# Down-projection ranks: plain float32 on half columns in place of three rounded passes

## The edit

The ranks of the down-projection are computed in plain float32, without a high and a low part. `la` is one float32 copy of the transposed weights, in four buffers. The two groups of 256 tokens become four tiles of 128 tokens (four sequences, 64 ranks); tile 0 and 2 use rank rows 0 to 63, tile 1 and 3 rows 64 to 127 (the other half of the array's columns and of PSUM's partitions). VectorE adds the two halves of rows in two instructions of 64 partitions. TensorE waits for `fact_done` before the ranks, and for `fal_done` before the down products.

```diff
-        la_hi = sb("la_hi", [P, 2, GPC * P], F32R)
-        la_lo = sb("la_lo", [P, 2, GPC * P], F32R)
+        la = sb("la", [P, 4, GPC * P])
...
             def transpose_la(u, slot, chunk_loads):
 
                 pe.wait_ge(ld_lw[slot], 16 * GPC * chunk_loads)
-                wait(pe, lal_done, u)
+                wait(pe, lac_done, u)
...
             def down_ranks(u, j):
 
-                pe.wait_ge(fal_done, u + 1)
-                pe.wait_ge(lal_done, u + 1)
-                wait(pe, td_acc, u)
-                for g in range(GPC):
-                    mm = three(pe, bank_g[:, col(g, GT)], la_hi[:, j % 2, col(g)], la_lo[:, j % 2, col(g)],
-                               fa_hi[:, col(g, GT)], fa_lo[:, col(g, GT)], True, True)
-                mm.then_inc(td_done, 1)
+                pe.wait_ge(fact_done, u + 1)
+                pe.wait_ge(lac_done, u + 1)
+                wait(pe, td_acc, 2 * u)
+
+                for tile in range(TPC):
+                    t = tile % 2
+                    mm = pe.matmul(bank_g[t * P // 2:(t + 1) * P // 2, col(tile)], la[:, j % 4, col(tile, P // 2)],
+                                   ft[:, col(tile)], start=True, stop=True)
+                    if tile >= TPC - 2:
+                        mm.then_inc(td_done, 1)
...
                 def downs():
+                    pe.wait_ge(fal_done, u)
...
                 act.wait_ge(la_done, u + 1)
-                act.activation(la_hi[:, slot, :], bank_v[:, 0:GPC * P], ACT.Copy).then_inc(lah_done, 1)
+                act.activation(la[:, la_slot, :], bank_v[:, 0:GPC * P], ACT.Copy).then_inc(lac_done, 1)
...
-                dve.wait_ge(lah_done, u + 1)
-                dve.tensor_tensor(la_lo[:, slot, :], bank_v[:, 0:GPC * P],
-                                  la_hi[:, slot, :].bitcast(F32), ALU.subtract).then_inc(lal_done, 1)
...
             def add_td(u, c):
-                dve.wait_ge(td_done, u + 1)
-                dve.tensor_tensor(td[:, ck(c)], td[:, ck(c)], bank_g[:, :], ALU.add).then_inc(td_acc, 1)
+                dve.wait_ge(td_done, 2 * u + 2)
+                for t in range(2):
+                    rows = slice(t * P // 2, (t + 1) * P // 2)
+                    at = td[rows, ck(c)].rearrange("p (g t n) -> p g t n", g=GPC, t=2)[:, :, t, :]
+                    src = bank_g[rows, :].rearrange("p (g t n) -> p g t n", g=GPC, t=2)[:, :, t, :]
+                    dve.tensor_tensor(at, at, src, ALU.add).then_inc(td_acc, 1)
```

More of the change, by code:

```diff
@@ L348, in build @@
         ld_lw = [sem(f"ld_lw{p}") for p in range(2)]
-        lbh_done, lbl_done, lah_done, lal_done = sem("lbh_done"), sem("lbl_done"), sem("lah_done"), sem("lal_done")
+        lbh_done, lbl_done, lac_done = sem("lbh_done"), sem("lbl_done"), sem("lac_done")
         la_done, td_done, td_acc = sem("la_done"), sem("td_done"), sem("td_acc")
@@ L976, in bdown @@
                     mm.then_inc(bd_done, 1)
-            pe.wait_ge(lal_done, FUNITS)
+            pe.wait_ge(lac_done, FUNITS)
             pe.wait_ge(fg_sil, FUNITS)
@@ L1250, in ranks_hi, with lora_hi @@
                 act.activation(rk_hi[:, :, ck(c)], rk[:, :, ck(c)], ACT.Copy).then_inc(rk_hi_done, 1)
-            def lora_hi(u, slot, slot_loads):
+            def lora_hi(u, slot, slot_loads, la_slot):
                 act.wait_ge(ld_lw[slot], 16 * GPC * slot_loads)
@@ L1270, in funit @@
                 if not (isinstance(i, int) and u == FUNITS - 1):
-                    lora_hi(u + 1, (j + 1) % 2, 4 * i + (j + 1) // 2 + 1)
+                    lora_hi(u + 1, (j + 1) % 2, 4 * i + (j + 1) // 2 + 1, (j + 1) % 4)
                 act.wait_ge(fact_done, u + 1)
@@ L1283, in _ @@
             copy_at(3)
-            lora_hi(0, 0, 1)
+            lora_hi(0, 0, 1, 0)
             ranks_hi(0)
@@ L1727, in mask_td @@
             def mask_td(c):
-                dve.wait_ge(td_acc, FUNITS - NC + c + 1)
+                dve.wait_ge(td_acc, 2 * (FUNITS - NC + c + 1))
                 at = td[:, ck(c)].rearrange("p (g b s) -> p g b s", g=GPC, s=SEQ)
```

## The computation

```python
def lora_add(base, inp, A, B):
    Ab = A[layer_idx][lora_indices]
    Bb = B[layer_idx][lora_indices]
    t = jnp.einsum('bri,bni->bnr', Ab, inp)
    return base + jnp.einsum('bor,bnr->bno', Bb, t) * SCALE
gate = lora_add(jnp.einsum('bnh,fh->bnf', x, W_gate), x, A_gate, B_gate)
up = lora_add(jnp.einsum('bnh,fh->bnf', x, W_up), x, A_up, B_up)
act = jax.nn.silu(gate) * up
down = lora_add(jnp.einsum('bnf,hf->bnh', act, W_down), act, A_down, B_down)
```

## Where the time went without the edit

| what | value |
|---|---|
| time, median of 3 runs | 2397.47 us (2397.2 to 2398.46) |
| the profiled execution, its own time | 2397.66 us |
| span of the profile | 2395.9 us |
| TensorE busy | 2363.7 us (99%) |
| VectorE busy | 1438.3 us (60%) |
| ScalarE busy | 1127.1 us (47%) |
| mean granted TensorE clock | 0.998 |
| chain that ended last, TensorE's share | 92% |

### One profiled run, no edit

The page is one execution under the profiler, slowest core; times in us unless marked ns, Lnnn a source line. Parts: engine busy times, 40 slices in busy tenths (PEclk is TensorE's granted clock), DMA queues, the critical chain, the costliest instruction groups (busy, mean ns, idle before and its releaser), DMA issues.

```text
span 2395.9 us, 41459 instructions
## 1 busy us (share of the span) xinstructions
PE 2363.7 (99%) x16350; PEld 2002.2 (84%) x16350; DVE 1438.3 (60%) x2051; ACT 1127.1 (47%) x1921; POOL 733.9 (31%) x797
## 2 busy tenths in 40 slices
PE   8999999999999999999999999999999999999998
PEld 6888888888888887788888888888887888888887
DVE  5556555656555567756565556565556656555558
ACT  5645555555545455645455555555554322222224
POOL 5323232333323232323232323333234421111111
PEclk9999999999999999999999999999999999999999
DMA  3211111111211121311111111112114121121122
GB/s 134 89 38 61 50 47 48 47 56 39 74 49 47 47 73 56 123 42 56 38 58 54 47 47 47 56 39 70 52 39 166 55 75 57 52 62 52 52 71 79
DMA packets 98216, 146.39 MB, mean 61 GB/s; under 512 B 6768, under 2 KB 76272, under 8 KB 97136
## 3 DMA queue, kind: packets, MB, share of 16 engines
q1 hardware_dynamic: 90096, 119.93, 15.2%
q0 software_dynamic: 7936, 23.86, 3.3%
HBM read 135.38 MB, written 8.39 MB: 60 GB/s over the span
## 4 chain that ended last, share of the span: by engine, by line
PE 92%; DVE 4%; ACT 2%; issue 2%; DMA 0%; POOL 0%; DVEq 0%; ACTq 0%; SPq 0%
PE bank L387 27%; PE bank L389 27%; PE bank L388 27%; PE bank L757 5%; PE bank L743 2%; PE bank L875 1%; DVE s_lo L1380 1%; PE bank L994 1%; PE bank L992 1%; DVE t L1429 0%; DVE tg L1407 0%; ACT go_hi L1082 0%; PE bank L848 0%; PE bank L974 0%; DVE t_lo L1361 0%
## 5 line engine op out<-in xcount | busy, mean ns | idle before, releaser
L387 PE MATMUL bank<-t_hi,s_hi 128*128 128x512 f32 x1330 | 536.2, 403 | 4.2 <-DVE tg L1407 2.3
L388 PE MATMUL bank<-t_lo,s_hi 128*128 128x512 f32 x1330 | 520.3, 391 | 0.0
L389 PE MATMUL bank<-t_hi,s_lo 128*128 128x512 f32 x1330 | 520.0, 391 | 0.0
L1380 DVE TENSOR_TENSOR s_lo<-raw,s_hi 128x512 fp32r<-128x512 f32 x381 | 324.1, 866 | 101.4 <-ACT s_hi L1032 100.5
L536 POOL TENSOR_TENSOR sq_acc<-sq_acc,sq 128x512 f32<-128x512 f32 x124 | 162.1, 1308 | 592.6 <-ACT sq L1070 592.6
L1050 ACT ACTIVATE snap<-bank 128x512 f32<-128x512 f32 x381 | 225.5, 596 | 196.3 <-PE bank L389 194.1
L1449 DVE TENSOR_TENSOR acc<-acc,bank 128x512 f32<-128x512 f32 x240 | 164.9, 687 | 229.4 <-PE bank L389 229.2
L387 PEld LDWEIGHTS bank<-t_hi,s_hi 128*128 128x128 f32 x1330 | 250.3, 188 | 56.0 <-issue 4.0
L389 PEld LDWEIGHTS bank<-t_hi,s_lo 128*128 128x128 f32 x1330 | 249.9, 188 | 53.5
L388 PEld LDWEIGHTS bank<-t_lo,s_hi 128*128 128x128 f32 x1330 | 250.4, 188 | 46.8 <-issue 0.2
L520 POOL TENSOR_TENSOR raw<-raw 128x256 f32<-128x256 f32 x127 | 99.8, 786 | 595.1 <-DMA raw<-set_w_dram 595.1
(11 more groups left out here) (156 smaller groups left out, 4387.9 us busy)
## 6 DMA issues: line engine op xcount, KB each, us to landing
raw<-set_w_dram SPq DMA_DIRECT2D x127, 512.0 KB, 3.8
raw_o<-out_w_dram SPq DMA_DIRECT2D x32, 512.0 KB, 4.4
fraw<-ffn_w_dram SPq DMA_DIRECT2D x33, 256.0 KB, 2.7
mb<-misc_dram SPq DMA_DIRECT2D x32, 129.0 KB, 4.1
acc<-x_tok_dram SPq DMA_DIRECT2D x4, 1024.0 KB, 5.8
xst<-x_t_dram SPq DMA_DIRECT2D x4, 1024.0 KB, 11.4
out_dram<-res SPq DMA_DIRECT2D x16, 256.0 KB, 2.0
h_spill_dram<-hst SPq DMA_DIRECT2D x4, 512.0 KB, 4.0
```

Source lines behind the costliest of these rows:

```text
L387: pe.matmul(dst, w_h, x_h, start=first, stop=False, skip_group_check=open_bank)
L388: pe.matmul(dst, w_h, x_l, start=False, stop=False, skip_group_check=open_bank)
L389: return pe.matmul(dst, w_l, x_h, start=False, stop=last, skip_group_check=open_bank)
L1380: dve.tensor_tensor(s_lo[:, w % 2, GROUPS[g], :], raw[:, w % 2, GROUPS[g], :], s_hi[:, w % 2, GROUPS[g], :].bitcast(F32), ALU.subtract).th ...
```

## Forecast, written ahead of the run

TensorE was taken to bound the feed-forward part; per unit 0.62 to 0.73 us replace 0.72 us, saving 4.4 to 0 us over 44 units. Likeliest 2397.5 - 3.5 = 2394 us, range 2388 to 2403 us.

## On the chip

The kernel needs nearly the same time, 0.27% more.

| kernel | median | runs | ratio to the kernel before |
|---|---|---|---|
| before | 2397.2 us (2393.95 to 2398.76) | 15 | 1 |
| changed | 2403.19 us (2401.39 to 2405.99) | 15 | 1.0027, interval [1.0019, 1.0035] |

The change makes the kernel slower by about 6 us, 0.27%. The profiled execution of it has a span of 2401.1 us, against 2395.9 us before, at the same granted clock (0.998).

The account below looks back on a forecast made before the run.

Parts of the forecast that it names:

- TensorE bounds the units, and the removed rounding and the extra wait before the down products lie off the path: Feed-forward part: over 363 us TensorE's matmul groups show no idle time before them, so only array time counts.
- Two halves take half the time: Rank matmuls of each unit: the two column halves run at the same time, 0.43 us at best against 0.86 us in a row.
- The slower case it feared: Rank matmuls of each unit: a matmul's second record holds back the next matmul, five steps, 0.53 us instead of 0.43 us.
- The switch costs about 0.19 us: Around each unit's ranks: 0.32 instead of 0.23 us before, 0.33 instead of 0.23 us for the first rounded matmul behind.
- VectorE's add in two halves lies off the path: VectorE's add of the ranks to td: splitting it adds no time, as only TensorE's array time counts.
- the forecast's cases for a unit: New ranks with switch in each of 44 units: 0.62 us (likeliest) to 0.73 us, or 1.05 us, against 0.72 us before.
- Slower by over 0.2%: Whole kernel: outcome given a chance of 0.19, beside 0.37 for faster by over 0.2% and 0.44 for within 0.2%.
- halves that don't overlap: Rank matmuls: halves of 64 columns don't overlap as quarters do; each unit pays 1.05 us, 0.33 us more, kernel 2412 us.

## Looking back

### Why the prediction was wrong

The forecast was 2394 us, a little faster, with a range of 2388 to 2403 us; the kernel takes 2403.19 us.

**The main cause.** Two losses of about the same size. The half-column ranks cost 0.35 us of switching in each of 44 units and so 0.783 us where the rounded passes cost 0.720 us: a unit grew from 10.613 to 10.673 us, and the stretch of the units from 474.8 to 477.5 us. And VectorE's add in two halves, 0.86 us in place of 0.68 us, pushes the last mask of `td` into GpSimd's four subtractions (the low part of y, the input of the last layer): the mask takes 6.08 us in place of 0.69 us, TensorE waits for what comes behind it, and the stretch behind the units takes 70.34 us in place of 67.06 us. 2.7 + 3.3 = 6.0 us, and the medians differ by 6.0 us.

**"TensorE bounds the units, and the removed rounding and the extra wait before the down products lie off the path": right.** TensorE has no idle time there in either kernel, and with the same waits but ranks on the whole array no gap stood around them.

**Two halves take half the time: right.** The forecast had 0.43 us for the matmuls, and the starts give four pairs of 109 ns, the two records of a pair 7 ns apart. The slower case it feared, that the second record of a matmul holds back the next matmul, isn't there: that would be five steps, and there are four. The semaphore increments of tile 2 and tile 3 sit on the two last records, 7 ns apart, so the records of these two tiles alternate. (The forecast's 0.53 us for five steps of 0.108 us should read 0.54; nothing hangs on it.)

**"The switch costs about 0.19 us": this step failed.** It was read from the attention scores by what stands before them (0.32 in place of 0.23 us) and behind the next rounded matmul (0.33 in place of 0.23 us). Both are there, 0.089 and 0.107 us. But the 0.39 us from the first score to the next rounded matmul also hold two more costs: the scores' groups of four start 53 ns apart the first time and 32 ns apart after that, and the next rounded matmul starts 146 ns after the last group (medians over the 128 sets, kernel before). Eight steps of 0.027 us are 0.22 us, so 0.17 us of the 0.39 were a cost too, and they were dropped when the stretch was replaced by the ideal 0.43 us of the halves. In the changed kernel the two are 0.051 and 0.100 us. With 0.35 us in place of 0.19 us the sum is 0.78 us in place of 0.62 us, and the forecast's own arithmetic turns from 0.10 us saved into 0.06 us lost per unit. (0.10 us in 44 units is 4.4 us; the forecast took 3.5 us off without saying why.) A kernel with the four rank matmuls in two visits, two and two, paid the switch twice: its unit was 0.354 us longer and its time 2417.96 us. With plain float32 ranks on the whole array there was no switch at all (0.87 us for four records of 0.216 us), but no overlap either, and the unit was 0.094 us longer than with halves, at 1.0051 of the time before. So halves do beat the whole array, and both lose to the rounded passes. In its part on packing small matmuls, under what overlaps and what doesn't, the page TensorE: Matmul & The Clock Gate of the Trainium skill says that weight loads overlap with matmuls in flight only where the row group differs. The load of the full weights behind the ranks would fit that: it starts 0.20 us after the last rank matmul, at the same moment as its own matmul. Other loads on the same 128 rows don't: the second pair's loads start at 53 and 60 ns, while the first pair is still running, and in the rounded stream a load starts 2 ns after the matmul ahead has started. So the row group alone doesn't explain the late loads of this trace.

**"VectorE's add in two halves lies off the path": this step failed.** It holds in the loop: with only the add in halves a unit took 10.613 us, as before. It isn't true of the last unit, where add and mask follow each other and 0.08 us separated the mask from GpSimd's subtractions. Three kernels show it. The changed kernel with one add: mask 0.69 us, the stretch behind the units 67.2 us, time 2400.61 us. The changed kernel with both halves but GpSimd held back until the mask was done: mask 0.69 us, that stretch 67.2 us, 2401.16 us. The kernel before with only the add in halves: not a nanosecond more per unit, but mask 6.09 us, that stretch 71.3 us and 2401.96 us, 4.6 us over the kernel before beside it. The page SBUF — State Buffer of the Trainium skill, in the section on the two separate sides, says that VectorE with two SBUF inputs and a GpSimd operation that reads SBUF need the same pair of ports, and that one of them blocks wholly for the other's instruction. The trace agrees that one blocks: the mask reads `td` and `const`, both in SBUF, and ends 0.56 us after GpSimd's last subtraction (2357.06 against 2351.55 + 4.95 = 2356.50). It shows one thing more. The mask was held for all four subtractions and not for one, and by the records it had begun 0.57 us before them. The kernel before has a contrast: beside the same four subtractions VectorE's adds of one input in SBUF and one in PSUM keep their 0.69 us.

```profile
2351.14 0.69 DVE L1738 TENSOR_TENSOR acc<-acc,bank 128x512 f32<-128x512 f32 x1 [1.69 <-PE bank L974]
```

That the ports are what they collide on is the page's word; the runs show that the overlap with GpSimd's subtractions is the cause, and the contrast fits a price for the second input in SBUF, but they don't show which resource it is.

**The range and the chances.** The range left 0.2 us too little above, since the forecast's cases for a unit ended at 0.73 us and then jumped to 1.05 us, and no case had a cost outside the units. That the number came so near the range is no merit of the reasoning: neither loss was in it. Slower by over 0.2%, which is what happened, had a chance of 0.19, and its one reason, halves that don't overlap (2412 us), isn't what made it so.

**What stays open.** Whether the 0.35 us is a drain of the array, a weight load that can't be hidden, or both, isn't told apart; only its four places, its sum and the two late loads at its ends are shown. How often the kernel before meets the same collision at the end, with 0.08 us of room, was not measured. Nothing shows why an overlap of 0.1 us holds the mask for the whole run of subtractions.

### What to carry to other kernels

When column parts replace work of the whole array, count the matmuls and then the switch as a whole: from the last full-array matmul before to the second one after, here 0.35 us above the streaming time, once per visit; so gather such matmuls in one visit, or keep them out of a stream of full-array matmuls. If the price is read from another stage, take the ideal time off that whole stretch and carry all of the rest: here 0.17 us beside the 0.19 us that were seen. An engine that waits in the loop can be on the path at the end of the kernel: look there at what stands beside its last instructions, here GpSimd's subtractions in SBUF, 0.08 us away.

### What the runs showed of the hardware that was not expected

- Plain float32 matmuls of the whole array between rounded ones cost nothing but their own time: 0.87 us for two of 256 columns, four records of 0.216 us. Three rounded passes in place of each cost less, 0.72 us for both. The longer distance to the second rounded matmul behind them (0.42 in place of 0.23 us) is not a gap; the first one only shows its start early (28 ns after the last record).
- A VectorE instruction of 0.69 us took 6.08, 6.09, 6.07 and 4.93 us in the four kernels in which it met GpSimd's run of four subtractions. In each of those it ended 0.56 us after the whole run, no matter whether its record began 0.6 us before the run or 0.6 us behind its start. In the changed kernel the overlap that set it off was 0.12 us by the records; where the mask ended 0.06 us ahead of the run, in the changed kernel with one add, it kept its 0.69 us.
